# Constant matmuls in the front of the one-expert stages, and one early load of the expert table

**Profile.** The page is one execution under the profiler, slowest core; times in us unless marked ns, Lnnn a source line. Parts: engine busy times, 40 slices in busy tenths (PEclk is TensorE's granted clock), DMA queues, the critical chain, the costliest instruction groups (busy, mean ns, idle before and its releaser), DMA issues. The chain is left out here.

```text
span 1173.4 us, 24381 instructions
## 1 busy us (share of the span) xinstructions
PE 794.3 (68%) x8708; PEld 636.3 (54%) x8708; DVE 569.5 (49%) x1809; ACT 350.6 (30%) x891; POOL 598.1 (51%) x586
## 2 busy tenths in 40 slices
PE   2556766724969999847366766606788729779982
PEld 2544655622536666637245655506688618758872
DVE  7734422127646666579444312245544256645532
ACT  2311221103943343233111211102355414225551
POOL 0378888860036666400578888830477600027771
PEclk9999997665979999876557976755799959759997
DMA  7953333362000000008833333376111130241125
GB/s 232 230 123 46 46 49 45 44 111 73 1 1 2 0 0 0 2 1 224 221 47 44 48 46 46 41 159 221 44 53 53 43 80 1 76 173 48 53 50 158
DMA packets 115842, 86.01 MB, mean 73 GB/s; under 512 B 17778, under 2 KB 106100, under 8 KB 115124
## 3 DMA queue, kind: packets, MB, share of 16 engines
q1 hardware_dynamic: 86196, 55.89, 17.2%
q0 software_dynamic: 29568, 29.12, 14.5%
HBM read 50.70 MB, written 34.28 MB: 72 GB/s over the span
## 5 line engine op out<-in xcount | busy, mean ns | idle before, releaser
L841 POOL DMA_INDIRECT sum<-s_y,s_index x128 | 205.0, 1602 | 39.0 <-issue 35.7
L1473 POOL DMA_INDIRECT s_xs<-normed,s_source x78 | 77.7, 996 | 186.8 <-DVE s_target L1561 163.7
L820 POOL DMA_INDIRECT s_got<-dispatch,s_index x128 | 127.3, 995 | 49.1 <-issue 35.7
L1487 POOL DMA_INDIRECT token_out<-s_y,s_target x78 | 77.6, 995 | 38.5 <-DVE s_y L1582 19.6
L572 DVE TENSOR_TENSOR s_y<-banks,s_weight 128x512 f32<-128x512 f32 x32 | 22.1, 691 | 153.1 <-POOLq L838 132.3
L1636 ACT ACTIVATE s_h_t<-banks,s_current 128x128 f32<-128x128 f32 x312 | 88.7, 374 | 4.6 <-PE banks L1734 4.0
L1748 PE MATMUL banks<-s_experts,s_h_t 128*128 x624 | 84.4, 278 | 2.7 <-DVE s_y L1582 2.7
L1734 PE MATMUL banks<-s_xs_t,s_current 128*128 128x128 f32 x624 | 84.3, 279 | 0.0
L1734 PEld LDWEIGHTS banks<-s_xs_t,s_current 128*128 128x128 f32 x624 | 80.9, 201 | 0.4
L1748 PEld LDWEIGHTS banks<-s_experts,s_h_t 128*128 128x128 f32 x624 | 75.8, 191 | 3.9 <-issue 3.4
L743 PE MATMUL banks<-s_gate_up,s_got_t 128*128 128x128 f32 x256 | 57.2, 393 | 22.0 <-ACT s_got_t L638 22.0
(11 more groups left out here) (276 smaller groups left out, 1821.9 us busy)
## 6 DMA issues: line engine op xcount, KB each, us to landing
sum<-zeros SPq DMA_DIRECT2D x4, 2048.0 KB, 13.1
s_experts<-in_L_ffn_in SPq DMA_DIRECT2D x2, 2068.0 KB, 9.7
s_gate_up<-in_L_ffn_gate_up SPq DMA_DIRECT2D x2, 2048.0 KB, 9.3
dispatch<-s_xn SPq DMA_DIRECT2D x8, 512.0 KB, 9.0
s_down<-in_L_ffn_down SPq DMA_DIRECT2D x4, 1024.0 KB, 11.2
s_xn<-sum SPq DMA_DIRECT2D x8, 512.0 KB, 6.2
s_xn_t<-sum SPq DMA_DIRECT2D x8, 512.0 KB, 6.9
normed<-s_xn SPq DMA_DIRECT2D x8, 512.0 KB, 3.8
```

Of the source, the lines that this page charges most:

```text
L820: pool.indirect_dma_start(got[:, step % RING, n % GROUP, :], None, dispatch, bass.IndirectOffsetOnAxis(ap=index[:, n:n + 1], axis=0)).then ...
L841: pool.indirect_dma_start(sums[expert % 2], bass.IndirectOffsetOnAxis(ap=index[:, c:c + 1], axis=0), y[:, step % 2, c % GROUP, :], None, c ...
L1473: pool.indirect_dma_start(xs[:, n % XRING, :], None, normed, bass.IndirectOffsetOnAxis(ap=source[:, n:n + 1], axis=0)).then_inc(gathered[n ...
L1487: pool.indirect_dma_start(dram["token_out"], bass.IndirectOffsetOnAxis(ap=target[:, n:n + 1], axis=0), y[:, n % RING, :], None).then_inc(r ...
```

**Old kernel.**

- median of three: 1178.17 us (1174.6 to 1179.72)
- the profiled execution, its own time: 1175.21 us
- its span in the trace: 1173.4 us
- mean granted TensorE clock: 0.82 of full speed
- busy: TensorE matmuls / weight loads: 794.3 / 636.3 us
- busy: VectorE / ScalarE / GpSimd: 569.5 / 350.6 / 598.1 us
- front of the first one-expert stage, up to its first gather: about 794 to 829 us
- front of the second, up to its first gather: about 1011 to 1046 us

**Reference program.**

```python
def _L1_ffn_ref(x, router_w, router_b, w1, b1, w2, b2, game_emb):
    B, S, H, I, E = (2, 128, 128, 512, 8)
    logits = jnp.einsum('bsh,he->bse', x, router_w) + router_b
    expert_idx = jnp.argmax(logits, axis=-1)
    out = jnp.zeros_like(x)
    n_experts = w1.shape[0]
    for e in range(n_experts):
        mask = (expert_idx == e)[..., None]
        sel = x + 0.1 * game_emb[e]
        h = jax.nn.gelu(jnp.einsum('bsh,hi->bsi', sel, w1[e]) + b1[e], approximate=False)
        y = jnp.einsum('bsi,ih->bsh', h, w2[e]) + b2[e]
        out = jnp.where(mask, y, out)
    return out
...
x = x + 0.5 * _L0_ffn_ref(_layernorm(x, axis=-1), ...)
x = x + _L0_attn_ref(_layernorm(x, axis=-1), ...)
x = x + 0.5 * _L0_ffn_ref(_layernorm(x, axis=-1), ...)
x = x + 0.5 * _L1_ffn_ref(_layernorm(x, axis=-1), ...)
x = x + _L1_attn_ref(_layernorm(x, axis=-1), ...)
x = x + 0.5 * _L1_ffn_ref(_layernorm(x, axis=-1), ...)
```

**Patch.** A table in SBUF of 512 columns of ones is added. TensorE multiplies it by a 128x128 matrix of ones, into a PSUM bank that is not read before it is written again, at these places of a one-expert stage: 8 times at the start, twice in each of the 8 groups between the transposes and the router's matmuls of the group before, 14 times after the last router matmul, and 1, 2, 2 and 3 times among the small matmuls that follow. The table of experts is allocated once, from the second routed stage on; its three loads are issued in that stage, after the second of 16 updates of x with the shared expert, and the stages that follow don't load it again. The embedding column is scaled once, at the start of the first one-expert stage.

```diff
@@ -160,16 +160,29 @@
             self.sbuf(f"{n}_bf", [P, P], BF16) for n in ("upper", "later", "before"))
         self.earlier_bf, self.same_chunk_bf, self.next_expert_bf, self.next_set_bf = (
             self.sbuf(f"{n}_bf", [P, P], BF16) for n in ("earlier", "same_chunk", "next_expert", "next_set"))
+
+        self.filler_bf = self.sbuf("filler_bf", [P, BANK], BF16)
         self.tile_weight_bf = self.sbuf("tile_weight_bf", [P, SETS1], BF16)
         self.slot_number_bf = self.sbuf("slot_number_bf", [P, CAP], BF16)
         self.own_tile_size_bf = self.sbuf("own_tile_size_bf", [P, SET], BF16)
         self.ones_row8 = self.sbuf("ones_row8", [P, E1], F32)
         self.zeros = self.sbuf("zeros", [P, 10 * P], F32)
+        self.experts_loaded = nc.alloc_semaphore("experts_loaded")
         self.signals = {kind: Signals(self, kind) for kind in ("routed_moe", "gated_attention")}
 
 
         self.signals["top1_moe"] = Signals(self, "top1_moe", self.signals["gated_attention"].handles)
         self.signals["retention"] = Signals(self, "retention", self.signals["routed_moe"].handles)
+
+    def expert_table(self):
+
+        self.experts = self.sbuf("experts", [P, E1, EXPERT_COLS], F32)
+
+    def load_experts(self, sp):
+        sp.dma_start(self.experts[:, :, 0:B2_AT], self.dram["L1_ffn_in"]).then_inc(self.experts_loaded, 16)
+        sp.dma_start(self.experts[:, :, B2_AT:W2_AT],
+                     self.dram["L1_ffn_b2"].broadcast_to([P, E1, H])).then_inc(self.experts_loaded, 16)
+        sp.dma_start(self.experts[:, :, W2_AT:], self.dram["L1_ffn_w2"]).then_inc(self.experts_loaded, 16)
 
     def sbuf(self, name, shape, dtype, ctx=None):
         return (ctx or self.ctx).enter_context(self.nc.sbuf_tensor(name, shape, dtype))
@@ -329,6 +342,7 @@
             nc.vector.memset(m.zeros[:], 0.0).then_inc(derived, 1)
             nc.vector.memset(m.ones_bf[:], 1.0).then_inc(derived, 1)
             nc.vector.memset(m.ones_row8[:], 1.0).then_inc(derived, 1)
+            nc.vector.memset(m.filler_bf[:], 1.0).then_inc(derived, 1)
             dve.wait_ge(const_loaded, 16)
             nc.vector.tensor_copy(m.identity_bf[:], m.c("identity")).then_inc(derived, 1)
             nc.vector.tensor_copy(m.upper_bf[:], m.c("upper")).then_inc(derived, 1)
@@ -463,6 +477,8 @@
 
                 if prepares:
                     m.signals[prepares].set_again(sp)
+                    sp.wait_ge(x_updated, ONE + 2)
+                    m.load_experts(sp)
                 sp.wait_ge(even_added, 16 * E0 // 2 * HALVES)
                 for n in range(PIECES):
                     sp.dma_start(xn[:, piece(n), :], sums_dram[0][:, piece(n), :]).then_inc(reloaded[n], 16)
@@ -1362,7 +1378,7 @@
     with stage(m, name, "top1_moe") as s:
         ln = LayerNorm(s)
 
-        experts, current = s.sbuf("experts", [P, E1, EXPERT_COLS]), s.sbuf("current", [P, RING, W2_AT])
+        experts, current = m.experts, s.sbuf("current", [P, RING, W2_AT])
         router, router_b = s.sbuf("router", [P, E1]), s.sbuf("router_b", [P, E1])
 
         xn = s.sbuf("xn", [P, TILES, H])
@@ -1414,6 +1430,7 @@
         up_banks = [m.banks[:, 2 + n, :] for n in range(UP_RING)]
         found_bank, index_bank = m.banks[:, 5, 0:LOOK * P], m.banks[:, 5, LOOK * P:LOOK * P + LOOK]
         y_banks = [m.banks[:, 6 + n, 0:H] for n in range(2)]
+        filler_bank = m.banks[:, 7, :]
         normed = dram["normed"]
         normed_dram = normed[0:TOKENS, :].rearrange("(n p) h -> p n h", p=P)
         token_out = dram["token_out"][0:TOKENS, :].rearrange("(n p) h -> p n h", p=P)
@@ -1443,9 +1460,6 @@
                 for n in range(PIECES):
                     sp.wait_ge(xn_ready, ONE + PIECE * n + PIECE)
                     sp.dma_start(normed_dram[:, piece(n), :], xn[:, piece(n), :]).then_inc(xn_stored, 16)
-                sp.dma_start(experts[:, :, 0:B2_AT], dram["L1_ffn_in"]).then_inc(experts_loaded, 16)
-                sp.dma_start(experts[:, :, B2_AT:W2_AT], dram["L1_ffn_b2"].broadcast_to([P, E1, H])).then_inc(experts_loaded, 16)
-                sp.dma_start(experts[:, :, W2_AT:], dram["L1_ffn_w2"]).then_inc(experts_loaded, 16)
                 if not last:
                     m.signals["retention"].set_again(sp)
                 for u in range(RING):
@@ -1492,6 +1506,11 @@
             @block.vector
             def _(dve):
                 nc.vector.memset(chosen[:, 0:1], 0.0)
+                if not last:
+                    dve.wait_ge(m.experts_loaded, 48)
+                    nc.vector.tensor_scalar(experts[:, :, EMB_AT], experts[:, :, EMB_AT], EMB_SCALE, None,
+                                            ALU.mult).then_inc(emb_scaled, 1)
+                    dve.wait_ge(emb_scaled, ONE + 1)
                 ln.on_vector(dve)
                 dve.wait_ge(small_loaded, ONE + SMALL)
                 ln.normalise_all(lambda t: xn[:, t, :], xn_ready)
@@ -1590,11 +1609,7 @@
                 dve.wait_ge(owner_summed, ONE + 1)
                 nc.vector.tensor_scalar(owner[0:1, :], owner_bank, 1.0, None, ALU.mult).then_inc(owners_ready, 1)
                 place(0)
-                dve.wait_ge(experts_loaded, ONE + 48)
-                nc.vector.tensor_scalar(experts[:, :, EMB_AT], experts[:, :, EMB_AT], EMB_SCALE, None,
-                                        ALU.mult).then_inc(emb_scaled, 1)
                 dve.wait_ge(owners_ready, ONE + 1)
-                dve.wait_ge(emb_scaled, ONE + 1)
                 fetch(0)
                 compare(1)
                 fetch(1)
@@ -1649,6 +1664,13 @@
 
             @block.tensor
             def _(pe):
+
+                def fill(count):
+
+                    for _ in range(count):
+                        nc.tensor.matmul(filler_bank, m.ones_bf[:], m.filler_bf[:], start=True, stop=True)
+
+                fill(8)
                 pe.wait_ge(small_loaded, ONE + SMALL)
 
                 def transposed(i):
@@ -1669,9 +1691,11 @@
                     if i >= 2:
                         pe.wait_ge(xt_ready, ONE + i - 1)
                     transposed(i)
+                    fill(2)
                     if i:
                         routed(i - 1)
                 routed(GROUPS - 1)
+                fill(14)
 
                 def members(g, shift):
 
@@ -1686,6 +1710,7 @@
                     nc.tensor.matmul(rank_bank[:, P * g:P * g + P], members(g, 0), m.upper_bf[:], start=True, stop=False)
                     last = nc.tensor.matmul(rank_bank[:, P * g:P * g + P], members(g, 1), m.later_bf[:], start=False, stop=True)
                 last.then_inc(ranks_summed, 1)
+                fill(1)
                 pe.wait_ge(route, ONE + 6)
                 nc.tensor.matmul(total_bank, m.same_chunk_bf[:], tile_count[:], start=True, stop=True).then_inc(totals_summed, 1)
                 pe.wait_ge(route, ONE + 9)
@@ -1755,13 +1780,16 @@
                         add_up(k)
 
                 pe.wait_ge(ranks_ready, ONE + 1)
+                fill(2)
                 find(0)
                 pe.wait_ge(begun_ready, ONE + SETS1)
                 for g in range(SETS1):
                     last = nc.tensor.matmul(owner_bank, m.ones_bf[:, 0:1], begun[:, g, :], start=(g == 0), stop=(g == SETS1 - 1))
                 last.then_inc(owner_summed, 1)
+                fill(2)
                 add_up(0)
                 find(1)
+                fill(3)
                 add_up(1)
                 transpose(0)
                 find(2)
@@ -1770,7 +1798,7 @@
                 add_up(2)
                 transpose(2)
                 pe.wait_ge(owners_ready, ONE + 1)
-                pe.wait_ge(experts_loaded, ONE + 48)
+                pe.wait_ge(m.experts_loaded, 48)
                 up(1)
                 for n in range(SLOT_TILES):
                     turn(n)
@@ -1929,8 +1957,10 @@
         m = Machine(nc, ctx, dram)
         prologue(m)
         for n, (build, options) in enumerate(stages):
+            if n == 2:
+                m.expert_table()
             build(m, f"s{n}", **options)
-        nc.clear_and_free_semaphores([*m.own, 
+        nc.clear_and_free_semaphores([*m.own, m.experts_loaded,
             *(h for kind in ("routed_moe", "gated_attention") for h in m.signals[kind].handles),
             *(h for signals in m.signals.values() for h in signals.indirect)])
         nc.all_engine_barrier()
```

More of the change, by code:

```diff
@@ L128 @@
     "top1_moe": (
-        "ln_stats_ready ln_step ln_root_ready small_loaded experts_loaded cleared emb_scaled xn_ready "
+        "ln_stats_ready ln_step ln_root_ready small_loaded cleared emb_scaled xn_ready "
         "xn_stored xt_summed xt_ready logits_summed route onehot_ready counts_summed totals_summed "
@@ L1389, in top1_moe @@
         gelu_warm = s.sbuf("gelu_warm", [P, 1])
-        (small_loaded, experts_loaded, cleared, emb_scaled, xn_ready, xn_stored, xt_summed, xt_ready, logits_summed,
+        (small_loaded, cleared, emb_scaled, xn_ready, xn_stored, xt_summed, xt_ready, logits_summed,
```

(2 more changed lines are left out.)

**Forecast.** TensorE at 1.2 GHz was taken to set the pace in a one-expert stage's front, GpSimd in its loop. 1178 - 19 (9 to 10 us per stage, two stages) + 2 (early load) = 1161 us, range 1150 to 1188.

**Outcome.** The kernel now needs 0.66% less time.

| | before | after |
|---|---|---|
| median of 20 | 1176.61 us (1173.83 to 1179.72) | 1172.02 us (1159.63 to 1177.34) |
| ratio, 95% interval | | 0.9934 (0.9917 to 0.9952) |
| the profiled execution, its own time | 1175.21 us | 1177.34 us |
| its span, mean granted clock | 1173.4 us, 0.82 | 1175.5 us, 0.833 |

A forecast was written before the change was run, and what follows sets the result against it.

The forecast's parts named there:

- the clock stays high: In the front's groups of both one-expert stages, TensorE's clock stays high: a group takes 1.65 us, the eight 13.2.
- bad case: One-expert stages: added columns too sparse, clock stays at 1.2 GHz through the groups, 1194 us; slower had chance 0.20.
- The gain of a stage: Each one-expert stage gains 9 to 10 us, 19 for both, from its groups, look-up and first expert tiles.
- the 7 us: Eight groups in a one-expert stage's front: 13.2 us in place of about 20, about 7 us less.
- the look-up and the first expert tiles: After the groups, partly at the low clock before; the change should bring the first scatter 2 to 3 us nearer.
- GpSimd's wait ahead of its first scatter: GpSimd waits 3.11 us for the first scatter after its six gathers: room for 2 to 3 us.
- What the front gains reaches the end: After the front of a one-expert stage GpSimd sets the loop's pace, so the front's gain reaches the end.
- The table: Early load removes 4.6 MB from the front's DMA window, so no wait there; may cost the routed stage 1 to 2 us.

**Why the prediction was wrong.**

**The outcome.** The forecast was 1161 us from 1178, 1.4% faster. Measured was a ratio of 0.9934 (0.9917 to 0.9952), a median of 1172.02 us in place of 1176.61. The direction was right. The size was less than half of the forecast by the ratio (0.66%), and about a quarter by the medians (4.6 of 17 us).

**The main cause: the clock of the last stage's groups.** The step that failed is "the clock stays high", which the sum took for the 8 groups of transposes and router matmuls of both stages. The constant matmuls (fillers, from here on) at the start of a stage, ahead of these groups, had no term in it. The step held in the first stage of every traced execution with constant matmuls in the groups. In the last stage the clock was lost; by the times and the one trace this was so in 12 of 20 executions, which took 1171 to 1177 us, while the other eight took 1160 to 1165 us. In the traced execution, one of the twelve, the eight constant matmuls at the start ran at the high clock in 1.67 us, TensorE then waited 1.60 us for the first normalised tiles, and the granted clock fell from 1.00 to 0.50 at about 1011 us and stayed there until near the end of the 14 after the groups. That a pause must be filled longer when the clock is high, since the same fillers take half the time (1.7 us here, 3.2 us in the first stage), was missed. Three variants that kept these eight were traced as well (without fillers in the groups, with four in each, and with the table loaded as before); in each TensorE waited 1.59 or 1.60 us in the last stage, and the clock fell 0.8 to 1.5 us into the groups. With 16 in place of 8 at the start of the last stage alone, the wait was gone, the clock was 1.00 through the groups, and the kernel took 1162.69 us (0.9868, 0.9845 to 0.9892), with none of four executions above 1165 us; with 24 none of five was above 1169 us; with nothing at the start nine of 12 took 1175 us or more.

**The groups have a part in it.** With four fillers in each group and still eight at the start, the clock fell after the same wait but was back at 1.00 some 3 us later, and all six executions took 1169.04 to 1172.51 us. With two in each group a lost clock did not come back in 25 us. So what the forecast named as the cause of its bad case, added columns too sparse among the router's matmuls, is right for a clock that is already lost. Without any filler in the groups a raised clock fell within three groups, and ten executions took 1170.31 to 1176.17 us.

**Why executions of one kernel differ.** Even with nothing at the start, a standstill of 5.41 us in the traced execution, three of 12 executions took 1160 to 1165 us. What decides between the two is not shown. The Trainium skill says on its page "TensorE: Matmul & The Clock Gate", in Part 1 on the clock gate, that the activity window which the gate looks at is free-running and that one kernel therefore differs from run to run. By that rule the same pause lies differently to the window from one execution to the next. The two clusters agree with it; no trace here shows the phase of the window, and of no kernel were executions of both clusters traced.

**The opposite case was sized nearly right.** The forecast's other side was that the clock stays low in the groups: 7 us more for the 16 fillers among them, 3 us for the 14 after them, 2 us back at the start of the loop, so 8 us lost in a stage. In the last stage of the traced execution the groups took 1036.16 - 1009.79 = 26.4 us in place of 20.2, VectorE waited 2.82 us for the counts in place of 0.31, some 1.5 us came back between there and the first scatter, and the front as a whole took 52.4 us in place of 45.2: 7.2 us lost. But the forecast let both stages go that way together and never one alone, and its 1194 us for that lies above the upper end of its own range, 1188.

**The gain of a stage was too large.** At the high clock a stage was to gain 9 to 10 us; it gained 6.0 us (38.8 in place of 44.8 us from the layer norm to the first scatter). The groups gave 5.7 of the 7 us: one takes 1.71 us, not 1.65, and eight with the filling of the first 14.5 us, not 13.2. The other term that was sized too large is the look-up and the first expert tiles, from the choice of experts to the first scatter. The 2 to 3 us expected there were 0.1 (833.76 - 812.77 = 21.0 us in place of 839.70 - 818.60 = 21.1) in the first stage, and 0.6 in the last one with 16 at the start (1045.67 - 1024.65 = 21.0 in place of 1056.87 - 1035.28 = 21.6): between the groups and the first scatter lie waits, and in these two the few fillers there did not hold the clock. It fell at 819.8 us in the first stage and was 0.52 over 10 us of that stretch with 16 at the start. Where it stayed high the stretch was shorter: 835.39 - 815.66 = 19.7 us in the first stage of the execution traced with 24 at the start of the last, 1.4 us less than before, and 1050.07 - 1030.65 = 19.4 us in the last stage with four fillers in each group, 2.2 us less. GpSimd's wait ahead of its first scatter, in which the forecast saw the room for this gain, was 2.89 us in the first stage after 2.81.

**What the front gains reaches the end.** This step held. From the first scatter of the last stage to the end it took 116.5 us before, 116.8 after, and 116.6 with 16 at the start. From that of the first stage to the last layer norm it took 1011.64 - 839.70 = 171.9 us before and 1006.33 - 833.76 = 172.6 after.

**The table.** It was to cost 1 to 2 us in the routed stage, and to cost nothing in the shorter front. The loads raised the DMA share of a 20 us window of the routed stage from 0.32 to 0.92, and GpSimd was busy for 16.0 us of it in place of 16.3. With the early load alone the kernel took 1176.18 us against 1177.17 (0.9983, 0.9967 to 0.9999). So it has a small gain, at most 4 us, in place of the small cost, and it is not what moved the time. With the constant matmuls alone, and the table loaded in the front, VectorE waited 0.62 us for the table in the first stage, whose front was 1.0 us longer; four executions took 1162.14 to 1175.11 us.

**What to carry to other kernels.**

Fillers that hold TensorE's clock have to fill a pause by the time they take at the high clock, half of that at the low one: size them by the wait that is left before the next real matmul in a trace at the high clock, and look at the list of all executions and not only at a median, as a median hides two clusters 12 us apart. Fillers between useful matmuls cost their own time in each group, so close the pause before them first: that gave 1162.7 us here, and denser groups with the pause left open 1170.0 us. The two together were not run. A filler ahead of a wait in an in-order queue is free only if it ends before the wait does, at either clock.

**What the runs showed of the hardware.**

**Busy all the time, and at the low clock.** TensorE was busy for all of 20 us with transposes and 8-column float32 matmuls, and its clock stayed at 0.50 before the change. With the clock first raised to 1.00 and nothing added in the groups, it fell to 0.50 within three groups, without a pause. In the kernel with 16 at the start of the last stage it fell in the first stage just behind groups that had held it, when the 14 constant matmuls of 512 columns had begun, again without a pause.

**Both levels can last on the same instructions.** The groups with two 512-column matmuls in each ran at 1.00 for all of their 14.5 us in one stage and at 0.50 for all but the first 1.2 of 26.4 us in the other stage of the same execution. With four in each, a clock that had fallen was back after some 3 us.

**No cost of a large load beside indirect DMAs was seen.** 4.6 MB were loaded while GpSimd gathered and scattered rows. 279 GB/s were moved in a window of 20 us in place of 46 (before, then after; busy us and instructions of TensorE, its weight loads, VectorE, ScalarE and GpSimd, then clock, DMA share and GB/s):

```profile
640.00:660.00 20.00, 14.90 (x98) 12.08 (x96) 7.74 (x18) 4.44 (x10) 16.34 (x13) 1.00 0.32 46
...
640.00:660.00 20.00, 15.01 (x101) 12.44 (x100) 7.75 (x18) 4.37 (x9) 16.04 (x14) 1.00 0.92 279
```

The stage that follows began its layer norm at 795.00 us in place of 794.95, but one trace of each does not settle that: the seven traces with the early load have it between 791.6 and 797.9 us, the two without at 793.6 and 795.0. The times above, with the early load alone at 0.9983, are the better sign.

What stays open: which executions keep the clock over a pause, and what makes the 5 us of spread within each cluster. By the fronts of the traced executions a kernel with both stages at the high clock should lie 6.0 + 6.3 = 12.3 us below before; the eight quick executions of the change (middle 1161.0 us) lie 15.6 us below, and the early load, at 1 us by the medians, makes up only part of that. Each kernel has one traced execution.
